# Expert blocks of a routed feed-forward stage: one release threshold per scatter, eight row buffers, gathers nine blocks ahead

**Trace summary.** The page is one execution under the profiler, slowest core; times in us unless marked ns, Lnnn a source line. Parts: engine busy times, 40 slices in busy tenths (PEclk is TensorE's granted clock), DMA queues, the critical chain, the costliest instruction groups (busy, mean ns, idle before and its releaser), DMA issues.

```text
span 916.1 us, 21068 instructions
## 1 busy us (share of the span) xinstructions
PE 875.3 (96%) x6717; PEld 681.3 (74%) x6718; DVE 529.8 (58%) x1545; ACT 448.4 (49%) x1061; POOL 367.3 (40%) x457
## 2 busy tenths in 40 slices
PE   7999999999999999999999999799999999999993
PEld 5566777566777566777666776599999999899983
DVE  4677767787767687767777885645542222222221
ACT  3725376625368544358563338635444444444440
POOL 3340003161223152322131222436867665666664
PEclk9999999999999999999999999989999999999997
DMA  4100001300000300000232008394445343434330
GB/s 127 48 1 2 1 2 35 105 1 2 1 1 26 115 2 1 1 2 1 87 100 92 1 2 233 119 318 100 75 70 79 62 69 58 62 60 63 58 52 4
DMA packets 49772, 51.24 MB, mean 56 GB/s; under 512 B 12832, under 2 KB 42912, under 8 KB 49696
## 3 DMA queue, kind: packets, MB, share of 16 engines
q0 software_dynamic: 16768, 19.01, 13.1%
q1 hardware_dynamic: 30608, 31.11, 10.9%
q10 hardware_dynamic: 2320, 0.14, 0.2%
HBM read 33.13 MB, written 19.06 MB: 57 GB/s over the span
## 4 chain that ended last, share of the span: by engine, by line
PE 75%; DMA 9%; DVE 5%; issue 4%; POOL 3%; SPq 1%; ACT 1%; ACTq 0%; POOLq 0%; DVEq 0%
PE PS L729 13%; PE PS L1218 10%; PE PS L1229 9%; PE PS L1112 8%; PE PS L766 7%; DMA out_dram<-low,row_of 5%; PE PS L917 4%; PE PS L839 3%; PE PS L845 3%; PE PS L834 3%; PE PS L938 3%; PE PS L1037 3%; DMA low<-rows_scratch,token_of 2%; PE PS L933 2%; POOL out_dram L566 2%
## 5 line engine op out<-in xcount | busy, mean ns | idle before, releaser
L1218 PE MATMUL PS<-low 128*128 128x128 f32 x1264 | 155.6, 277 | 0.0
L1486 DVE TENSOR_REDUCE neg_max<-PS 128x1 f32<-128x1024 f32 (+1 forms) x96 | 117.3, 1222 | 62.7 <-PE PS L845 21.8
L2125 DVE TENSOR_SCALAR low<-PS,slot_gate 128x256 f32<-128x256 f32 x79 | 38.2, 484 | 197.2 <-PE PS L1229 131.2
L1229 PE MATMUL PS<-arena,low 128*128 x632 | 149.3, 380 | 0.0
L1218 PEld LDWEIGHTS PS<-low 128*128 128x128 f32 x1264 | 149.2, 194 | 0.2
L1346 ACT COPY arena<-PS 128x1024 f32<-128x1024 f32 x96 | 98.2, 1023 | 83.0 <-PE PS L729 82.9
L729 PE MATMUL PS<-ident,arena 128*128 128x128 f32 x1008 | 133.1, 276 | 5.3 <-ACT arena L1346 3.6
L729 PEld LDWEIGHTS PS<-ident,arena 128*128 128x128 f32 x1008 | 115.4, 144 | 25.7 <-issue 16.3
L1424 ACT ACTIVATE low<-PS 128x512 f32<-128x512 f32 x79 | 47.2, 597 | 157.8 <-PE PS L1218 157.7
L1229 PEld LDWEIGHTS PS<-arena,low 128*128 128x128 f32 x632 | 114.3, 191 | 12.2
L1333 ACT ACTIVATE arena<-PS,neg_max 128x1024 f32<-128x1024 f32 x64 | 71.6, 1119 | 63.6 <-DVE neg_max L1486 63.5
(11 more groups left out here) (280 smaller groups left out, 1366.1 us busy)
## 6 DMA issues: line engine op xcount, KB each, us to landing
arena<-in_L_ffn_W_dram SPq DMA_DIRECT2D x32, 512.0 KB, 8.1
out_dram<-t SPq DMA_DIRECT2D x4, 1024.0 KB, 9.4
arena<-in_x_dram SPq DMA_DIRECT2D x3, 1024.0 KB, 6.5
rows_scratch<-arena SPq DMA_DIRECT2D x4, 512.0 KB, 3.8
rows_scratch<-arena SPq DMA_DIRECT2D x8, 256.0 KB, 2.7
low<-rows_scratch,token_of POOLq DMA_INDIRECT x79, 2.9
out_dram<-low,row_of POOLq DMA_INDIRECT x79
arena<-in_x_dram SPq DMA_DIRECT2D x2, 512.0 KB, 4.9
```

What stands on the lines that cost most here:

```text
L1218: mm = pe.matmul(PS[:, 2 + p, hc * P:(hc + 1) * P], w1_now[:, p, c * H + hc * P:c * H + (hc + 1) * P], xgT[:, p, c, :], start=c == 0, stop ...
L1229: mm = pe.matmul(PS[:, 6 + p, 0:D], hT[:, p, c, :], w2_sb[:, bass.ds(e * (HC * D) + c * D, D)], start=c == 0, stop=c == HC - 1)
L1486: dve.tensor_reduce(dst, src, AX.X, ALU.max, negate=True).then_inc(s_max, 1)
```

**Starting point.**

| | before |
|---|---|
| time, median of 3 runs | 918.74 us (914.8 to 920.31) |
| profiled execution, its own time | 917.86 us |
| its span | 916.1 us |
| TensorE busy | 875.3 us (96%) |
| VectorE, ScalarE, GpSimd busy | 529.8, 448.4, 367.3 us |
| granted TensorE clock, mean | 0.99 |
| share of the chain that ended last: TensorE, DMA | 75%, 9% |
| TensorE's waits for gathered rows, 590 to 917 us | 6.5 us, 6 times |
| TensorE busy from 700 to 760 us | 60.00 us |
| TensorE busy from 760 to 900 us | 136.82 us |

**Task.**

```python
def _L0_conv_ref(x, ...):            # 1: attention over the 1024 pixels of each of 4 images
    theta, phi, g = xf @ W_theta + b_theta, xf @ W_phi + b_phi, xf @ W_g + b_g      # 256 -> 32
    attn = softmax(einsum('bnf,bmf->bnm', theta, phi))
    return x + (attn @ g) @ W_out + b_out

def _L1_attn_ref(x, ...):            # 2: Nystrom attention, 8 heads of 32, 128 landmarks
    kernel_1 = softmax(q @ k_l.T); kernel_2 = softmax(q_l @ k_l.T); kernel_3 = softmax(q_l @ k.T)
    attn = kernel_1 @ (iterative_pinv(kernel_2, 6) @ (kernel_3 @ v))
    return attn @ w_out.T + b_out

def _L1_ffn_ref(x, W_gate, W1, W2):  # 3: top 2 of 16 experts for each of 4096 tokens
    probs = softmax(xf @ W_gate)
    top_g, top_i = top_k(probs, 2)
    gates = zeros((T, E)).at[arange(T)[:, None], top_i].set(top_g)
    for W1e, W2e, ge in zip(W1, W2, gates.T):        # 256 -> 512 -> 256
        y = y + ge[:, None] * (gelu(xf @ W1e) @ W2e)
    return y

x = _L0_conv_ref(x, ...)             # x: 4 x 32 x 32 x 256, float32
t = _to_tokens(x)
t = t + _L1_attn_ref(_ln_t(t), ...)
t = t + _L1_ffn_ref(_ln_t(t), ...)
```

**Patch.** The gathered rows get a tile of their own with eight buffers instead of four, each with a semaphore, and the gather of block n + 9 instead of n + 6 is issued ahead of the scatter of block n. SyncE releases the scatter of block n on two waits: a constant one, for the scatter of block n - 2, and one with a threshold loaded from a fixed address, for the scatter of block n - 1 if it belongs to another expert, and otherwise for the scatter four before that one. VectorE makes the table of thresholds with fewer operations. The loops over blocks on SyncE are written out, and those of TensorE and VectorE take eight blocks a pass instead of four, so that the buffer is known. A wait on a semaphore of the attention stage ahead of the first gathers goes, as the rows no longer lie on that stage's memory.

```diff
@@ -66,7 +66,8 @@
     ROUNDS = BLOCKS // 4
     OPEN = 5
     CELLS_AT = 11
-    LEAD = 6
+    LEAD = 9
+    ROWS_IN = 8
     LAST = range(4 * ROUNDS, BLOCKS)
     NO_ROW = 4 * T
     IN_TURN = 4
@@ -229,15 +230,16 @@
         block_row = sb("block_row", [P, 1])
         past = sb("past", [P, E])
         block_expert = sb("block_expert", [P, 1])
-        block_no = sb("block_no", [P, BW])
-        first_of = sb("first_of", [P, 2, BW])
-        release_early = sb("release_early", [P, SURE, 4], I32)
-        release_late = sb("release_late", [P, BW - SURE, 4], I32)
+        landed_all = sb("landed_all", [P, BW])
+        count_i = sb("count_i", [P, BW], I32)
+        first_of = sb("first_of", [P, BW])
+        release_early = sb("release_early", [P, SURE], I32)
+        release_late = sb("release_late", [P, BW - SURE], I32)
         expert_row = sb("expert_row", [P, 2, BW])
 
         w1_sb = arena[:, 0:E * KC * H]
         w2_sb = arena[:, E * KC * H:E * (KC * H + HC * D)]
-        xg = low[:, 0:4 * (D + 2)].rearrange("p (b d) -> p b d", b=4)
+        xg = sb("xg", [P, ROWS_IN, D + 2])
         xgT = low[:, 1040:1552].rearrange("p (b c n) -> p b c n", b=2, c=KC)
         w1_now = low[:, 1552:3600].rearrange("p (b n) -> p b n", b=2)
         hT = low[:, 3600:4624].rearrange("p (b c n) -> p b c n", b=2, c=HC)
@@ -335,7 +337,7 @@
         experts_loaded = sem("experts_loaded")
         second_loaded = sem("second_loaded")
         blocks_mm = sem("blocks_mm")
-        xg_loaded = [sem(f"xg_loaded{u}") for u in range(4)]
+        xg_loaded = [sem(f"xg_loaded{b}") for b in range(ROWS_IN)]
         y_stored = [sem(f"y_stored{u}") for u in range(4)]
         xt_mm = sem("xt_mm")
         xgT_ready = sem("xgT_ready")
@@ -482,8 +484,8 @@
             def gather(n):
 
                 rows = rows_dram[0:EARLY * P] if n < SURE else rows_dram
-                pool.indirect_dma_start(xg[:, n % 4, :], None, rows,
-                                        bass.IndirectOffsetOnAxis(ap=token_of[:, n:n + 1], axis=0)).then_inc(xg_loaded[n % 4], 16)
+                pool.indirect_dma_start(xg[:, n % ROWS_IN, :], None, rows,
+                                        bass.IndirectOffsetOnAxis(ap=token_of[:, n:n + 1], axis=0)).then_inc(xg_loaded[n % ROWS_IN], 16)
 
             add_bias(0)
             pool.wait_ge(prep_copied, 2)
@@ -535,7 +537,6 @@
                         pool.wait_ge(tokens_ready, 1)
                         pool.wait_ge(gates_stored, 16)
                         pool.wait_ge(xn2_stored, 16 * 3 * (B - 1))
-                        pool.wait_ge(q_mm, B * 4)
                     if i == B - 1 and NT - 2 <= t < NT + 2:
                         gather(t - (NT - 2))
                 pool_steps.close()
@@ -548,7 +549,8 @@
                         pool.wait_ge(gates_stored, 16 * 2)
                         pool.wait_ge(xn2_stored, 16 * 3 * B)
                         pool.wait_ge(out_stored, 16 * B)
-                    pool.wait_ge(parts_made, n - 4 + 1)
+                    if n >= ROWS_IN:
+                        pool.wait_ge(parts_made, n - ROWS_IN + 1)
                     gather(n)
 
             def add_rows(n):
@@ -702,23 +704,23 @@
             sp.wait_ge(gate_mm, 2 * i + 1)
             both_in(15)
 
-            def landing(release, n):
-
-                landed = [sp.value_load(release[0:1, bass.ds(n, 1), u:u + 1].rearrange("p o u -> p (o u)"), min_val=16,
-                                        max_val=16 * (ROUNDS + 1)) for u in range(4)]
-                for u in range(4):
-                    sp.wait_ge(y_stored[u], landed[u])
+            def landing(n):
+
+                release, at = (release_early, n) if n < SURE else (release_late, n - SURE)
+                last = sp.value_load(release[0:1, at:at + 1], min_val=16, max_val=16 * (ROUNDS + 1))
+                sp.wait_ge(y_stored[(n - 2) % 4], 16 * ((n - 2) // 4 + 1))
+                sp.wait_ge(y_stored[(n - 1) % 4], last)
                 sp.sem_inc(scatter_ok, 1)
 
             sp.wait_ge(release_ready, 1)
             for n in range(IN_TURN, 2 * IN_TURN):
-                landing(release_early, n)
+                landing(n)
             loaded(range(15, E))
-            with sp.Fori(2 * IN_TURN, SURE) as n:
-                landing(release_early, n)
+            for n in range(2 * IN_TURN, SURE):
+                landing(n)
             sp.wait_ge(release_ready, 2)
-            with sp.Fori(0, BLOCKS - SURE) as n:
-                landing(release_late, n)
+            for n in range(SURE, BLOCKS):
+                landing(n)
 
             for u in range(4):
                 sp.wait_ge(y_stored[u], 16 * (ROUNDS + (u < len(LAST))))
@@ -1255,11 +1257,12 @@
             aside = {2: lambda: gate(B - 1), 3: lambda: gate_turned(B - 1), 7: late_ranks,
                      14: lambda: late_place(0), 15: late_turns, 16: lambda: late_place(1)}
 
-            def expert_block(i, u, again=True):
+            def expert_block(i, u, again=True, coming=None):
                 p = u % 2
                 n = i * 4 + u
                 if ahead(i, u, 2):
-                    turn_rows((u + 2) % 4, i + (u + 2) // 4, p)
+                    b, r = coming or ((4 * i + u + 2) % ROWS_IN, (4 * i + u + 2) // ROWS_IN)
+                    turn_rows(b, r, p)
                 if ahead(i, u, 1):
                     hidden(n + 1, 1 - p, again or u >= 1)
                 if isinstance(n, int) and n == 0:
@@ -1276,9 +1279,10 @@
                         aside[4 * r + u]()
             pe.wait_ge(tables_ready, 2)
             pe.wait_ge(second_loaded, E)
-            with pe.Fori(OPEN, ROUNDS) as i:
-                for u in range(4):
-                    expert_block(i, u)
+            with pe.Fori(0, (ROUNDS - OPEN) // 2) as j:
+                for u in range(ROWS_IN):
+                    m = 4 * OPEN + u + 2
+                    expert_block(j * 2 + (OPEN + u // 4), u % 4, coming=(m % ROWS_IN, j + m // ROWS_IN))
             for u in range(len(LAST)):
                 expert_block(ROUNDS, u)
 
@@ -1501,7 +1505,9 @@
             dve.wait_ge(consts_ready, 2)
             dve.tensor_copy(iota_e[:], iota_i[:, 0:E])
             dve.tensor_copy(block_row[:], iota_i[:, 255:256])
-            dve.tensor_copy(block_no[:], iota_i[:, 0:BW])
+            dve_chain0.link(dve, dve.tensor_scalar(count_i[:], iota_i[:, 0:BW], 3, None, ALU.add))
+            dve_chain0.link(dve, dve.tensor_scalar(count_i[:], count_i[:], 2, 4, ALU.logical_shift_right, ALU.logical_shift_left))
+            dve_chain0.link(dve, dve.tensor_copy(landed_all[:], count_i[:]))
             dve.tensor_copy(iota_lo[:], iota_i[:, 0:P])
             dve.tensor_copy(iota_hi[:], iota_i[:, 0:COLS])
             dve.memset(logits_now[:], 0.0)
@@ -1553,10 +1559,10 @@
                 dve.wait_ge(logits_in, 2 * (j + 1))
                 dve.memset(small[:, 4:5], 0.0).then_inc(sample_done, 1)
 
-            def rows_turned(n, p, u, bank=None):
+            def rows_turned(n, p, u, bank=None, b=None):
 
                 dve.wait_ge(xt_mm, n + 1)
-                dve.tensor_tensor(gate_parts[:, u, :], xg[:, u, D:D + 2],
+                dve.tensor_tensor(gate_parts[:, u, :], xg[:, u if b is None else b, D:D + 2],
                                   pick_of[:, bass.ds(n, 1), :].rearrange("p o k -> p (o k)"), ALU.mult).then_inc(parts_made, 1)
                 dve.tensor_copy(xgT[:, p].rearrange("p c n -> p (c n)"), PS[:, p if bank is None else bank, 0:D]).then_inc(xgT_ready, 1)
                 dve.wait_ge(parts_made, n + 1)
@@ -2014,14 +2020,10 @@
             def releases(part, first, release):
 
                 e, span = expert_row[0:1, part, :], slice(first, first + release.shape[1])
-                alone(dve.memset(first_of[0:1, 0, 0:1], 0.0))
-                alone(dve.tensor_tensor(first_of[0:1, 0, 1:BW], e[:, 1:BW], e[:, 0:BW - 1], ALU.not_equal))
-                alone(dve.tensor_tensor(first_of[0:1, 0, :], first_of[0:1, 0, :], block_no[0:1, :], ALU.mult))
-                alone(dve.tensor_tensor_scan(first_of[0:1, 1, :], first_of[0:1, 0, :], zero_col[0:1, :].broadcast_to([1, BW]), 4.0, ALU.max, ALU.add))
-                for u in range(4):
-                    ins = dve.tensor_scalar(release[0:1, :, u], first_of[0:1, 1, span], float(3 - u), None, ALU.add)
-                alone(ins)
-                dve.tensor_scalar(release[0:1], release[0:1], 2, 4, ALU.logical_shift_right, ALU.logical_shift_left).then_inc(release_ready, 1)
+                alone(dve.memset(first_of[0:1, 0:1], 0.0))
+                alone(dve.tensor_tensor(first_of[0:1, 1:BW], e[:, 1:BW], e[:, 0:BW - 1], ALU.is_equal))
+                alone(dve.scalar_tensor_tensor(first_of[0:1, :], first_of[0:1, :], -16.0, landed_all[0:1, :], ALU.mult, ALU.add))
+                dve.tensor_scalar(release[0:1], first_of[0:1, span], 16.0, None, ALU.max).then_inc(release_ready, 1)
 
             def late_starts():
 
@@ -2111,10 +2113,10 @@
```

(10 more changed lines are left out.)

**After the run.** Faster: a run takes 1.3% less time than it did.

| | before | after |
|---|---|---|
| time, median | 916.77 us (914.28 to 920.31, 4 runs) | 903.41 us (902.58 to 905.93, 4 runs) |
| ratio, 95% interval | | 0.987 (0.9833 to 0.9908) |
| span of the profiled execution | 916.1 us | 904.2 us |
| first to last eviction of a block's product | 605.42 to 902.06: 296.6 us | 606.28 to 897.75: 291.5 us |
| start of the last eviction to the end of the span | 14.0 us | 6.5 us |

The blocks end 5.2 us sooner counted from the first eviction, the stretch behind them is 7.6 us shorter, and the first eviction comes 0.9 us later: 5.2 + 7.6 - 0.9 = 11.9 us, the difference of the two spans. So the end of the blocks and the stretch behind them both count.

What follows compares the result with a forecast made beforehand. The prediction took the chain of waits through the scatters to set the end: 7.6 us saved in the tail plus 1 to 2 us from the middle, about 9 us, 918.7 to 909.5 us, range 905 to 914.

Steps and rivals of the forecast that it cites:

- steps between experts: Expert stage, scatters of two blocks of different experts: the second starts 4.59 us after the first; these waits were to stay.
- The tail: Last seven scatters, every 3.27 us, SyncE's time for four loads and waits; one load was to save 7.6 us.
- the six last steps: Between the last seven scatters: about 1.9 to 2.0 us each, together 12 us instead of 19.6.
- The middle: Scatters before the end: steps inside an expert from 3.27 to 3.19 us, two odd steps shorter; 1 to 2 us saved.
- What the prediction put off the path: TensorE, idle 3.2 us for rows between 760 and 900 us: deeper gathers return 3 us, but scatters still set the end.
- The counter-argument: Waiting for the scatter two before holds scatters inside an expert 4.6 us a step; tail adds 8 us, about 926 us.
- Three more gathers ahead of the first scatter: Start of the scatters on GpSimd: some 3.9 us of extra gathers, claimed to vanish in its early slack.

**Why the prediction was right in direction and too small.**

**Result and cause.** The change made the kernel 1.3% faster (ratio 0.987, 0.9833 to 0.9908), below the range that had been forecast (905 to 914 us around 909.5; measured 903.41). The main cause is the time that SyncE takes for one release. Before, from block 32 on, four loads at computed addresses, four waits and a loop took 3.27 us a block, more than the 3.18 us that GpSimd needs for a gather and a scatter. With the steps between experts, which wait for a landing and take some 4.7 us, the scatters needed 3.87 us a block, and TensorE 3.735. With SyncE's loops alone written out, and the four loads and four waits as before, the ratio was 0.9917 (0.99 to 0.9934). With the release of the change alone, and four row buffers and gathers six ahead as before, it was 0.9892 (0.9874 to 0.9911); with the buffers and gathers alone it was 0.9997 (0.9981 to 1.0013). And when the whole change was given six loads of one threshold for each release, so that the last scatters came 3.34 us apart, it was 1.6% slower than the kernel before.

**The tail: right in its cause, in part by luck in its size.** The prediction said that the last seven scatters are held by the time that SyncE takes for four loads and waits, and that the tail would lose 7.6 us. From the start of the last eviction to the end of the span it went from 14.0 to 6.5 us, 7.6 less before rounding. But the six last steps, put at 12 us, took 13.7, so they gave 5.9 us and not 7.6: the scatters caught up with TensorE and then waited for products, and the last one starts 0.90 us after its eviction, where it was 8.83. What made up for it came from ahead of these steps: scatter 72 started 7.3 us after its eviction, where it was 10.6. That the whole comes to the forecast 7.6 is luck. With the new release alone the six steps took 12.0 us. Nor were the loads and waits the whole of the 3.27 us: with the loops alone written out the step fell to 2.34. In the whole change with its threshold loaded four times the steps of the tail were 2.27 us, and 3.34 with six, so one load costs about 0.53 us, and a release with one some 0.7 us (an estimate from these two), below GpSimd's 1.86.

**The middle: the term that was mis-sized.** The prediction let the scatters still set the end behind TensorE, with 1 to 2 us to be had there, and held the steps between experts for fixed. That step failed. The scatters took 8.2 us less over the 64 steps from scatter 8 to scatter 72: 247.8 us became 239.6. The 36 steps inside an expert (those under 3.5 us before) fell from 116.3 to 113.3 us. Of these 3.0 us, 1.4 are one step, from scatter 70 to 71, which has no gather left between (1.88 us), as the gathers end three blocks sooner; the rest, 1.6 us, is near the 1 us that was forecast. The 28 others, which had been held for fixed, fell from 131.5 to 126.3: this is the larger miss. One of them, from scatter 11 to 12, waited for no landing and gave 1.1 of these 5.2 us. The 239.6 us are 3.74 us a block, against 3.87 before, and TensorE's pace is 3.735. So a mean saving of 0.13 us a block turned a queue of scatters that fell behind TensorE into one that keeps up with it. Both parts of the change have a share in that: the 64 steps took 243.1 us (3.80 a block) with the release alone, which was enough for TensorE, and 245.6 with the gathers alone, where the steps between experts shortened to 129.1 us and those inside one did not. Behind block 32 the release alone brought the steps between experts from 92.5 to 90.1 us, as much as the whole change (90.2). Why these steps shorten, with the release or with the gathers, was not tried and stays open.

**What the prediction put off the path came back on it.** It gave TensorE about 3 us and then held that they would not reach the end. From the first to the last eviction TensorE needed 296.6 us before and 291.5 after, and this 5.2 us is as real a part of the gain as the tail. All of it lies behind block 38: from the eviction of block 8 to that of block 38 both kernels took 112.81 us. Up to there the scatters ran at most 8.2 us behind the evictions; from there on they fell up to 11.2 us behind, and only then did gathers queued six blocks ahead come too late. SyncE's two loops fit that: in the first, up to block 32, its releases inside an expert came mostly 3.0 to 3.1 us apart, under GpSimd's 3.18, and the 16 such steps took 51.0 us before and after alike; in the second they came 3.27 us apart. After, the scatters are never more than 8.9 us behind.

**The buffers and gathers: not what gave TensorE its time.** The prediction put TensorE's time down to nine gathers ahead in eight buffers. The release alone gave nearly all of it (292.2 us from first to last eviction). The gathers alone took the waits for rows behind the first block away too, and VectorE then waited 25.6 us for its four result buffers; the end did not move. What the gathers add to the release is some 2 us by the two ratios, and their intervals overlap, so it isn't resolved by these runs.

**The counter-argument did not come.** The wait for the scatter two before might have held every scatter inside an expert for a full landing of 4.6 us. In the trace after, such scatters follow each other in 3.18 us, and in 1.86 us where GpSimd has no gather between: two scatters in flight are enough. The Trainium skill, page "DMA: Bandwidth & Descriptors", section "Anatomy of one DMA — SWDGE (gpsimd) path", puts the fixed cost of a DMA from GpSimd at about 2 us, most of it the receipt of the write. The trace is in keeping with that and doesn't settle it: a scatter lands 3.74 us after its start, 2.15 us after its instruction's 1.59 us, and the last ones land 2.51 us after their start; no run here parts the receipt from the moving of the rows.

**Three more gathers ahead of the first scatter** cost nothing that can be seen: the first scatter starts 2.5 instead of 0.8 us after its eviction, and evictions 8 to 38 are unchanged.

**What to carry to other kernels.**

Give the pace of each link of a chain in us per block, the one that only passes a permission on too: a release of 3.27 us beside 3.18 and 3.735 looks harmless, yet it let the queue of scatters fall behind until TensorE waited, left a backlog behind the last block, and cost 1.1% of the kernel (ratio 0.9892 with the new release alone). Where several links lie within some per cent of each other, don't let a saving in one vanish "because the next one still bounds": add up the whole chain after the change, all kinds of steps, and see which link is longest then. More buffers and earlier loads help only the link that waits for them; here they alone turned TensorE's waits for rows into VectorE's waits for landings, at the same total (ratio 0.9997).

**What the runs showed of the hardware.**

A threshold load on SyncE is slow work: the load itself is 0.26 to 0.28 us in the trace, but with its register work it costs 0.65 us at an address computed in a loop and about 0.53 us at a fixed one (an estimate: steps of 2.27 us with four loads, 3.34 with six). Writing the loops out, with the same loads and waits, took the release from 3.27 to 2.34 us and made the kernel 0.8% faster (ratio 0.9917, 0.99 to 0.9934). And the response is steep at the edge, where SyncE's pace passes GpSimd's 3.18 us: a release of 2.34 us gave 0.9917 of the time before; six loads of one threshold, with 3.34 us in the tail and often 3.42 in the middle, early blocks included, gave 1.016.
